# Strassen's seven quarter products in the odd MLP units, and an earlier h1, in an eight-core fused block

**Profiler page.** How to read it: one execution, slowest core, us unless ns; L and a number is a source line. 1 busy time by engine, 2 the same in 40 slices (tenths; PEclk the granted TensorE clock), 3 DMA queues, 4 the chain that set the end, 5 groups by cost and what they waited for, 6 DMA issues and landing times.

```text
span 416.1 us, 5158 instructions; the slowest of 8 cores (409.2 to 416.1 us)
## 1 busy us (share of the span) xinstructions
PE 403.2 (97%) x2012; PEld 338.5 (81%) x2012; DVE 304.2 (73%) x474; ACT 155.2 (37%) x230; POOL 112.5 (27%) x122
## 2 busy tenths in 40 slices
PE   6979999999999899999999999999999999999997
PEld 6857877999989788888888888888888888888886
DVE  6289998872698989667484836884775746988965
ACT  3278563449775135050412424050505242230400
POOL 1395999978286900000000000000000000100000
PEclk9899999979999989999999999999999999999999
DMA  6943102212100025231322322351213122342002
GB/s 160 299 184 138 66 2 101 102 37 91 78 0 2 0 102 191 76 96 52 106 89 101 102 101 101 106 198 69 103 43 136 56 101 102 116 187 102 0 2 101
DMA packets 7947, 39.51 MB, mean 95 GB/s; under 512 B 1138, under 2 KB 1522, under 8 KB 3828
## 3 DMA queue, kind: packets, MB, share of 16 engines
q1 hardware_dynamic: 6532, 29.74, 21.1%
q0 software_dynamic: 1392, 9.44, 6.3%
HBM read 38.14 MB, written 1.05 MB: 94 GB/s over the span
## 4 chain that ended last, share of the span: by engine, by line
PE 85%; DVE 7%; DMA 3%; ACT 1%; SPq 1%; POOL 1%; issue 1%; DVEq 0%
PE psum L167 26%; PE psum L168 25%; PE psum L169 25%; DMA x_prefix<-in_xp 3%; DVE a_lo L1364 2%; DVE soma L1024 1%; DVE temporal L1024 1%; PE psum L1655 1%; PE psum L1656 1%; PE psum L1663 1%; PE psum L1662 1%; PE psum L1661 1%; PE psum L1657 1%; PE psum L1679 1%; POOL w_lo L777 1%
## 5 line engine op out<-in xcount | busy, mean ns | idle before, releaser
L167 PE MATMUL psum<-a_hi,w_hi 128*128 128x512 f32 (+4 forms) x556 | 204.1, 367 | 3.0 <-DVE a_lo L1364 2.1
L168 PE MATMUL psum<-a_lo,w_hi 128*128 128x512 f32 (+4 forms) x556 | 202.6, 364 | 0.0
L169 PE MATMUL psum<-a_hi,w_lo 128*128 128x512 f32 (+4 forms) x556 | 202.0, 363 | 0.0
L167 PEld LDWEIGHTS psum<-a_hi,w_hi 128*128 128x128 f32 x556 | 106.6, 192 | 21.3 <-DVE a_lo L1364 2.6
L169 PEld LDWEIGHTS psum<-a_hi,w_lo 128*128 128x128 f32 x556 | 106.6, 192 | 16.8
L168 PEld LDWEIGHTS psum<-a_lo,w_hi 128*128 128x128 f32 x556 | 106.6, 192 | 16.5
L747 ACT ACTIVATE a_hi<-psum 128x512 fp32r<-128x512 f32 x48 | 28.4, 599 | 139.5 <-PE psum L169 139.4
L1391 DVE SCALAR_TENSOR_TENSOR a_lo<-psum,a_hi 128x512 fp32r<-128x512 f32 x48 | 32.7, 689 | 59.1 <-ACT a_hi L747 59.0
L509 ACT ACTIVATE w_hi<-raw 128x2048 fp32r<-128x2048 f32 x27 | 51.6, 1910 | 14.2 <-DMA raw<-in_wi,row_at 7.7
L798 POOL DMA_INDIRECT raw<-in_wi,row_at x4 | 3.9, 973 | 166.2 <-DVE x_prefix L1405 166.2
L1396 DVE TENSOR_TENSOR w_lo<-raw,w_hi 128x2048 fp32r<-128x2048 f32 x21 | 47.9, 2281 | 0.0
(11 more groups left out here) (260 smaller groups left out, 438.0 us busy)
## 6 DMA issues: line engine op xcount, KB each, us to landing
raw<-in_swi SPq DMA_DIRECT2D x8, 1024.0 KB, 4.8
raw<-in_swo SPq DMA_DIRECT2D x8, 1024.0 KB, 4.9
raw<-in_g SPq DMA_DIRECT2D x3, 1024.0 KB, 5.0
raw<-in_wg SPq DMA_DIRECT2D x2, 512.0 KB, 7.6
x<-in_xo SPq DMA_DIRECT2D x4, 256.0 KB, 7.8
x_prefix<-in_xp SPq DMA_DIRECT2D x1, 1024.0 KB, 13.4
raw<-in_wg SPq DMA_DIRECT2D x1, 1024.0 KB, 13.9
raw<-in_wsoma SPq DMA_DIRECT2D x1, 1024.0 KB, 14.1
```

Source lines behind the costliest of these rows:

```text
L167: pe.matmul(out, w_hi, x_hi, start=start, stop=False)
L168: pe.matmul(out, w_hi, x_lo, start=False, stop=False)
L169: return pe.matmul(out, w_lo, x_hi, start=False, stop=stop)
```

**Old kernel.**

| what | value |
|---|---|
| median of 3 runs | 416.16 us |
| profiled execution: its own time; span of its slowest core | 418.13 us; 416.1 us |
| spans of the eight cores | 409.2 to 416.1 us |
| busy: TensorE, VectorE, ScalarE, GpSimd | 403.2 (97%), 304.2 (73%), 155.2 (37%), 112.5 (27%) us |
| granted clock, die 0 and die 1 | 0.990, 0.987 |
| from 289 to 310 us: TensorE, VectorE, ScalarE busy | 21.00, 15.17, 6.01 us of 21 |
| from 352 to 373 us: the same | 21.00, 19.05, 6.12 us of 21 |
| VectorE remainder of a 128x512 hidden tile, of a 128x2048 weight tile | 689 ns, 2281 ns |
| VectorE scale-and-add of 128x512 in the head's path | 749 to 752 ns |
| VectorE: the last operation that makes the shares | starts at 401.04 us |
| share of the chain that ended last: PE, DVE, DMA | 85%, 7%, 3% |

**Task.**

```python
# layer 0
ctx = causal_ema(x, tau_ctx)
gate_in = jnp.concatenate([x, ctx], axis=-1)
wg = jax.nn.sigmoid(jnp.einsum('btc,ec->bte', gate_in, Wg) + bg)
gated = x * wg
h1 = jax.nn.gelu(jnp.einsum('btc,hc->bth', x, Wn1) + bn1, approximate=False)
mod = 0.5 + jax.nn.sigmoid(jnp.einsum('bth,dh->btd', h1, Wn2) + bn2)
traces = jax.vmap(lambda tau, m: causal_ema(gated * m[..., None], tau))(tau_raws, jnp.moveaxis(mod, -1, 0))
...
# layer 3: wi 512 x 2048, wo 2048 x 512
def _dense(x, wi_, wo_):
    return jax.nn.relu(x @ wi_) @ wo_
s0 = _dense(x, swi[0], swo[0])
s1 = _dense(x, swi[1], swo[1])
h = jax.nn.relu(jnp.einsum('bsd,bdf->bsf', x, wi_sel))
eo = jnp.einsum('bsf,bfd->bsd', h, wo_sel)
gate_in = jnp.concatenate([eo[:, 0], s0[:, 0], s1[:, 0]], axis=-1)
w = jax.nn.softmax(jax.nn.relu(gate_in @ g1) @ g2, axis=-1)
return eo * w[:, 0] + s0 * w[:, 1] + s1 * w[:, 2]
```

**Modification.** Units 3, 5, 7, 9 and 11 make their first product by Strassen's algorithm (the variant with shared sums): the weights are cut into quarters by input and hidden feature, the tokens by input feature and half, and seven products of quarters take the place of eight. The four sums of the tokens' quarters are made once, by GpSimd. The four sums of each weight's quarters are made by VectorE in the raw buffer, and split by ScalarE and VectorE. P1 and P2 share a bank's content through a copy: ScalarE reads three intermediate results (after P1, P6 and P7) from one bank, and VectorE adds them to two others. The second product of the unit before is cut in two and stands between the first five quarter products and the last two. The head's path is put in another order around this. Apart from it, the own h1 is taken up by ScalarE as soon as its table is loaded and by VectorE after the first own context chunk, two modulations stand ahead of the own context product and two within it, and the context's remainders are made between the scans. A few helpers with obvious bodies are left out below.

```diff
+FAST = (3, 5, 7, 9, 11)
...
+BANK_G, BANK_A, BANK_C = HIDDEN_BANK
...
         load_table(ACT.Gelu, 0)
+        h1_part(0)
         for k in range(K):
             context_weights_hi(k)
-        for k in range(K - 1):
+        own_context_hi(0)
+        h1_part(1)
+        for k in range(1, K):
             own_context_hi(k)
-        h1_part(0)
-        own_context_hi(K - 1)
-        h1_part(1)
...
+        def fast_unit(u):
+            n = nth(u)
+            part(u, 0, 0, BANK_G, P1_AT)
+            part(u, 1, 1, BANK_G, P6_AT)
...
+            relu(u, BANK_A, slice(0, HF), 0)
+            part(u, 2, 0, BANK_G, P7_AT)
+            act.wait_ge(part_added, 3 * n + 2)
+            relu(u, BANK_A, slice(HF, FC), 1)
+            if u + 1 < UNITS:
+                unit_weights_hi(u + 1)
+            act.wait_ge(fast_group, PRODUCTS * n + P4_AT)
+            relu(u, BANK_G, slice(HF, FC), 0)
+            act.wait_ge(part_added, 3 * n + 3)
+            relu(u, BANK_C, slice(0, HF), 1)
+            weight_hi(wo_tile(u))
...
+        for k in range(K):
+            dve.wait_ge(xo_loaded[k], 16)
+            if k == 1:
+                h1_part(0)
+            if k >= 2:
+                context_lo(k - 2)
+            context(ctx_o[:, k, 0:NT], x[:, k, OWN], k, ctx_start[:, k:k + 1]).then_inc(co_done, 1)
...
+        def weight_sums(u):
...
+            chain(dve.tensor_tensor(a22, a21, a22, ALU.add))
+            settled()
+            chain(dve.tensor_tensor(a21, a11, a21, ALU.subtract))
+            settled()
+            chain(dve.tensor_tensor(a11, a22, a11, ALU.subtract))
+            settled()
+            dve.tensor_tensor(a12, a12, a11, ALU.subtract).then_inc(w_sums_done, 1)
+
+        def weight_sums_lo(u):
...
+            dve.tensor_tensor(s_lo[:, 0:HE, :], t[:, 0:HE, :], f(s_hi[:, 0:HE, :]), ALU.subtract)
...
+            dve.tensor_tensor(next(s1), quarter(t, 1, 1), f(next(s1)), ALU.subtract)
+            dve.tensor_tensor(quarter(lo, 0, 1), quarter(t, 1, 0), f(quarter(hi, 0, 1)), ALU.subtract).then_inc(s_lo_done, 1)
+
+        def add_part(u, n, slot, bank, at, to):
...
+            dve.tensor_tensor(psum[:, to, :], psum[:, bank, :], parts_read[:, slot, :], ALU.add).then_inc(part_added, 1)
...
+        def plain_unit(u, m, q):
             hidden_lo(u, 0)
+            head_first(u, (0, 1))
...
+            if u + 1 in FAST:
+                head_first(u + 1, range(K))
+                hidden_lo(u, 3)
+                unit_weights_lo(u + 1)
+                weight_sums(u + 1)
+                weight_lo(wo_tile(u))
+                weight_sums_lo(u + 1)
...
+        def fast_unit(u, m, q):
+            last = u == UNITS - 1
+            if last:
+                fold_in(u)
+            add_part(u, 0, 0, BANK_A, P2_AT, BANK_A)
+            finish(u - 1)
+            half_lo(u, 0, BANK_A, slice(0, HF), 0)
+            dve.wait_ge(h_lo_done, u * FC + 1)
+            add_part(u, 2, 0, BANK_C, P5_AT, BANK_A)
+            if not last:
+                fold_in(u)
+            half_lo(u, 1, BANK_A, slice(HF, FC), 1)
+            if last:
+                finish(u)
+            half_lo(u, 2, BANK_G, slice(HF, FC), 0)
+            add_part(u, 1, 1, BANK_C, P3_AT, BANK_C)
+            half_lo(u, 3, BANK_C, slice(0, HF), 1)
+            if last:
+                weight_lo(wo_tile(u))
+                return
+            unit_weights_lo(u + 1)
+            weight_lo(wo_tile(u))
+            if m and q == 1:
+                head_gate(m - 1)
+            finish(u)
...
+        modulations(MODS[0:2])
...
+        own_context((0, 1))
+        modulations(MODS[2:D])
+        for j in range(2, K):
+            own_context((j,))
...
+        def quad(bank, a, x_hi, x_lo, first):
+
+            for c in range(HF):
+                out = psum[:, bank, c * 256:(c + 1) * 256]
+                for k in range(HE):
+                    a_hi, a_lo = a[0][:, k, cols_of(c)], a[1][:, k, cols_of(c)]
+                    pe.matmul(out, a_hi, x_hi[:, k], start=first and c == 0 and k == 0, stop=False, skip_group_check=True)
+                    pe.matmul(out, a_hi, x_lo[:, k], start=False, stop=False, skip_group_check=True)
+                    last = pe.matmul(out, a_lo, x_hi[:, k], start=False, stop=k == HE - 1, skip_group_check=True)
...
+        def first_products(u):
...
+            quad(BANK_G, p1[0], *p1[1], True)
+            quad(BANK_A, p2[0], *p2[1], True)
+            head_sum(("in", u - 1))
...
+            pe.wait_ge(s_lo_done, n + 1)
+            pe.wait_ge(part_read, 3 * n + 1)
+            quad(BANK_G, p6[0], *p6[1], False)
+            quad(BANK_C, p5[0], *p5[1], True)
+            pe.wait_ge(part_read, 3 * n + 2)
+            quad(BANK_G, p7[0], *p7[1], False)
+
+        def last_products(u):
...
+            quad(BANK_G, p4[0], *p4[1], False)
+            pe.wait_ge(part_added, 3 * n + 2)
+            quad(BANK_C, p3[0], *p3[1], False)
...
+                if u == UNITS and (j, c) == (1, 2):
                     gate_hidden()
-                if u == UNITS - 1 and (j, c) == (3, 1):
+                if u == UNITS and (j, c) == (2, 1):
                     gate_logits()
...
+            if u in FAST:
+                first_products(u)
+                stage_b(u - 1, head_sums(u), range(0, K // 2))
+                last_products(u)
+                stage_b(u - 1, head_sums(u), range(K // 2, K))
+                continue
```

More of the change, by code:

```diff
@@ L151 @@
 OUT_HALF = (slice(0, NT // 2), slice(NT // 2, NT))
+FAST = (3, 5, 7, 9, 11)
+PRODUCTS = 7
+P1_AT, P2_AT, P6_AT, P5_AT, P7_AT, P4_AT, P3_AT = range(1, PRODUCTS + 1)
+BANK_G, BANK_A, BANK_C = HIDDEN_BANK
+HF, HE = FC // 2, K // 2
+OWN_HALF = tuple(slice(OWN0 + c.start, OWN0 + c.stop) for c in OUT_HALF)
+X_SUMS = 4
 def f(ap):
@@ L219, in program @@
     gated_prefix = soma
+    xs = soma[:, :, 0:512]
     trace = (trace0, x_prefix)
@@ L389, in wait_raw, with hi_sem, wait_mlp_hi @@
             engine.wait_ge(raw_loaded[r % RAW_SLOTS], 16 * len(loads))
+    def hi_sem(n):
+        return mlp_wo_hi_done if n >= wo_tile(1) and (n - MLP0) % 2 else w_hi_done
+    def wait_mlp_hi(engine, n):
+        u, second = divmod(n - MLP0, 2)
+        engine.wait_ge(hi_sem(n), u if second else wi_tile(1) - SOMA + u)
     def wait_lo(engine, n):
@@ L400, in wait_lo, with nth, quarter, wait_hidden @@
             else:
-                engine.wait_ge(mlp_w_lo_done, n + 1 - wo_tile(1))
+                u, second = divmod(n - MLP0, 2)
+                engine.wait_ge(mlp_wo_lo_done if second else w_lo_done, u if second else wi_tile(1) - SOMA + u)
+    def nth(u):
+        return sum(v < u for v in FAST)
+    def quarter(t, i, j):
+        return t[:, HE * i:HE * (i + 1), 256 * j:256 * (j + 1)]
+    def wait_hidden(engine, u):
+        if u in FAST:
+            engine.wait_ge(fast_group, PRODUCTS * (nth(u) + 1))
+        else:
+            engine.wait_ge(hidden, FC * (u - nth(u) + 1))
     def wait_raw_free(engine, r):
@@ L416, in wait_raw_free @@
             engine.wait_ge(head_out_done if second else head_in_done, u + 1)
+            if u in FAST and not second:
+                engine.wait_ge(s_lo_done, nth(u) + 1)
     def wait_slot_free(engine, n):
@@ L436, in wait_slot_free @@
             u, second = divmod(before - MLP0, 2)
-            engine.wait_ge(y_group if second else hidden, (u + 1) * K)
+            if second:
+                engine.wait_ge(y_group, (u + 1) * K)
+            else:
+                wait_hidden(engine, u)
     def hidden_bank(u, c):
@@ L739, in _, with relu, part @@
         x3_part(1, OUTER)
-        for u in range(UNITS):
+        def relu(u, bank, rows, tokens):
+            act.activation(h_hi[u % 2][:, rows, OWN_HALF[tokens]], psum[:, bank, :].rearrange("p (c n) -> p c n", c=HF), ACT.Relu)\
+               .then_inc(h_hi_done, 1)
+        def part(u, n, slot, bank, at):
+            if (n, nth(u) > 0) != (0, True) and n in (0, 2):
+                act.wait_ge(part_added, 3 * nth(u) + n // 2)
+            act.wait_ge(fast_group, PRODUCTS * nth(u) + at)
+            act.activation(parts_read[:, slot, :], psum[:, bank, :], ACT.Copy).then_inc(part_read, 1)
@@ new lines, in weight_sums_hi @@
+        def weight_sums_hi(u):
+            raw_w, hi = raw_of(wi_tile(u)), w(wi_tile(u))[0]
+            act.wait_ge(w_sums_done, nth(u) + 1)
+            if nth(u):
+                act.wait_ge(fast_group, PRODUCTS * nth(u))
+            act.activation(s_hi[:, 0:HE, :], raw_w[:, 0:HE, :], ACT.Copy)
+            act.activation(s_hi[:, HE, :].rearrange("p (k f) -> p k f", k=HE), quarter(raw_w, 1, 1), ACT.Copy)
+            act.activation(quarter(hi, 0, 1), quarter(raw_w, 1, 0), ACT.Copy).then_inc(s_hi_done, 1)
@@ new lines, in unit_weights_hi @@
+        def unit_weights_hi(u):
+            if u not in FAST:
+                weight_hi(wi_tile(u))
+                return
+            n = wi_tile(u)
+            wait_raw(act, n)
+            wait_slot_free(act, n)
```

(131 more changed lines are left out.)

81 lines of the change are left out of this document (58 added, 23 removed).

**After the run.** The edit cost 3.7% of the run time.

The changed kernel took 432.06 us (median of 4 runs, 430.75 to 432.53) against 416.98 us of the kernel before in the same comparison: ratio 1.0371, 95% interval 1.0339 to 1.0402. The forecast was 417.0 us with a range up to 421.5. In some executions one die or both ran at a lower granted clock, whatever the kernel; the ratios here leave those executions out, the medians in us do not.

What follows compares the result with a forecast made beforehand. TensorE was taken to bound the twelve MLP units. The sum was 416.2 - 5.3 - 1.8 + 3 + 5.5 = 417.6, shaded to 417.0 us because VectorE's waits were stacked at their worst; range 412.0 to 421.5.

Steps and rivals of the forecast that it cites:

- TensorE's saving: In units 3, 5, 7 and 9, seven quarter products replace the plain first product: 1.3 us less each, -5.3 us.
- The late shares at the end: At the kernel's end, VectorE makes the shares about 10 us later, the end 5.5 to 6 us later.
- The front: Before the modulations, the own h1 taken up early fills most of TensorE's 2.6 us hole: -1.8 us.
- The waits inside the units: Around units 7, 10 and 11, VectorE's late remainders and sums hold up TensorE: +2, and +1 for smaller waits.
- a risk outside the sum: In every fast unit, VectorE's backlog delays raw buffers and the loads behind them, stopping TensorE: 422 us.

**Why the prediction was wrong.**

The forecast was 417.0 us, no change; the kernel took 432.06 us, 3.7% more. The main cause is that the odd units' seven quarter products save TensorE only 1.2 us a unit, while the work that feeds them comes too late in the order of VectorE, ScalarE and the load queues: with the front left as before, the Strassen units alone made the kernel 2.75% slower (427.80 against 416.61 us), through 8.4 us more of waits on TensorE and an end that came 5 us later behind its last product.

**TensorE's saving, forecast 1.3 us a unit: right.** Quarter matmuls of 256 columns started 0.119 us apart and those of 512 columns 0.23 us, so 84 took 10.0 us in place of 48 in 11.2. TensorE's clock was the full one over nearly all of the units. The Trainium skill, "TensorE: Matmul & The Clock Gate", section "Back-to-back issue gap", gives, as the gap of a matmul by itself, 262 cycles for 256 columns and 518 for 512, which at 2.4 GHz is an estimate of 109 and 216 ns. The trace agrees that the distance halves nearly in full, but its own distances are longer, and they are what counts here. For a stream of weight loads and matmuls the same section has 131 ns at 512 columns; the trace has 233 ns for it, and the measurement decides.

**The late shares at the end, forecast +5.5 to +6 us: right in size.** The forecast had the end that much behind TensorE's old schedule, without the saving of unit 11. From TensorE's last product to the end took 8.3 us on the mean of the cores, 3.2 before: 5.1 us more, or 3.9 with unit 11's own 1.2 us set against it. Taking four microseconds of VectorE's work out of each later Strassen unit left it at 8.5 us. Making the last unit plain, with the head's steps in their old order, brought it back to 3.3 us. The forecast's reason was some 27 us of VectorE's work in order from the last weight sums on; what set the time was the last part of it. VectorE had caught up when the last quarter product was done, and from there ran a chain: the last two hidden halves, the remainder of the second weights, and only then the head's output, the gate, the fold and the shares, 14.7 us from 404.5 to 419.1 us in the slowest core, and the final additions behind it. Whether the order alone would have mended it, with the last unit left by Strassen, was not run.

**The front, forecast -1.8 us: this step failed.** Taking up the own h1 earlier was to fill most of a 2.6 us hole of TensorE before the modulations. That took the hole in one core's trace for a gain of the whole kernel. In the kernel before, the stretch from h1 to the prefix gates took 21.4 to 27.1 us by core; with the h1 taken up early it took 23.6 us in each, a mean gain of 0.5 us at the gates. After it the first narrow sums still came 0.8 us later behind the gates (0.3 us of it a wait for the gated prefix), and TensorE ran longer at the lower clock in the following stretch (granted 0.66 between 75 and 90 us in the slowest core, 0.77 before; 0.82 against 0.92 on the mean of the cores), which is an estimate of 1.3 us. Alone, the front change made the kernel 0.6% slower, 2.5 us. Why the clock fell further was not tested; that it went down around the narrow matmuls in both kernels is all that the traces show.

**The waits inside the units, forecast +3 us: this step failed by size, and it is the largest miss.** They were 9.4 us more than before on the mean of the cores, and 2.0 us more went to the lower clock, for which the sum had no term; the forecast had even taken 0.6 us off because the waits were stacked at their worst. One part was named rightly: the remainders of the weight sums of units 7 and 11 came late because VectorE had too much to do ahead of them, and with most of the work on these sums left out those waits vanished (429.44 us in place of 432.06). The first hidden remainder of unit 10, too, came 8.6 us after the unit's start in place of 4.1, the 4.5 us later that had been forecast. The other part was put down only as a risk outside the sum, raw buffers and loads delayed by VectorE, at 422 us. The head step of the unit before was moved into the Strassen unit; it frees the raw buffer on which the next loads in order wait, and the load of the next unit's weights was therefore issued at 345.91 us, needed 8.13 us, and held up ScalarE, which served it before two hidden parts, one of them ready and the other held up through the first. Moving that one call behind the hidden parts took 3.3 us of waits from TensorE and brought the kernel to 1.0280 of the one before, from 1.0371. The sum had no term for the load that stands ahead in the queue. The Trainium skill, "Perfetto Trace Analysis", section "Tensor Engine Instruction (MATMUL, LD_WEIGHTS)", calls ScalarE, VectorE and GpSimd strictly first in, first out; the trace agrees: ScalarE stood 7.4 us at the weights, and the hidden parts behind them came after.

With all four causes taken away at once (the front as before, ScalarE's hidden parts first, most of the weight sums left out, the last unit plain), the kernel took 418.09 against 421.26 us of the one before on the same chip, 0.9% less. The granted clock was 0.981 against 0.972, an estimate of 2.4 to 3.3 us of that, so this shows that the named costs make up about all of the loss, and no gain. The 2.0 us of low clock in the units came with the waits: each of its nine stretches in the eight cores began within 1.5 us of the end of a wait of 1.7 us or more, and the kernel before had none there. What stays open is why some waits of that length brought one and others did not.

**What to carry to other kernels.**

Trading one engine's matmuls for another engine's additions cost 3.7% here, although the matmuls were saved as forecast. Check first that every new operand is ready in the order in which all engines and load queues serve their work: follow for each late operand not only its own buffer, but the load that stands before it in the same queue, and what the engine that waits for it has behind it. A head or softmax that must be known before the last additions should get its own look: what was put ahead of it in the last unit here showed at the end as 5 us. A hole in TensorE on the slowest core is worth filling only if the same hole is there on the others and the engine that it next waits for gets its input earlier, too.

**What the runs showed of the hardware.**

A load of 1 MB took 8.03 us (plain) and 8.13 us (gathered by rows) from issue to landing where the load before it in the queue had been issued 0.4 to 1.3 us earlier; the medians of such loads in the pages are 4.8 us (plain, the kernel before) and 5.8 us (gathered, the changed kernel). The granted clock fell to 0.55 between 75 and 90 us in the slowest core of the changed kernel, after a 1.5 us wait and in a stretch with narrow matmuls (16 columns); from the first of these to the next landmark that core took 69.4 us, and three other cores, which had 0.89 there, 65.0 to 65.1.
